# First layer of a routed feed-forward and attention kernel: form of the clearing stores, order of the x loads, and a wait ahead of the row scatters

### What is the reference?

```python
x = x + 0.5 * ffn(layernorm(x))      # 16384 tokens of 256 floats
x = x + attn(layernorm(x))
x = x + 0.5 * ffn(layernorm(x))

def ffn(xt):
    probs = softmax(xt @ w_router)                       # 32 experts
    top1 = argmax(probs); gate = probs[top1]
    pos = cumsum(onehot(top1), axis=0)[token, top1] - 1  # running count over all tokens
    accepted = pos < C                                   # C = 640
    slot = where(accepted, top1 * C + pos, E * C)
    buf = zeros(E * C + 1, H).at[slot].set(xt)
    y = (silu(buf @ w_gate) * (buf @ w_up)) @ w_down     # by expert
    return xt + where(accepted, y[slot] * gate, 0)
```

### What was edited?

Three things change in `route`. The clearing store is written as one run of 10 x 262 floats for each partition, where it was 10 rows for each partition (`fill` is also used for the second layer's slots). A quarter of x is loaded after every third clearing store instead of every second: six quarters among the stores instead of eight, the others behind them. Before its two scatters, the pair p of tiles waits until ScalarE has made the turn copies of p + 18 pairs, or all 64.

```diff
         def fill(sp, k, n):
-            rows = (slots1[0:DROP], slots2)[k].rearrange("(n p k) d -> n p k d", p=P, k=FR)
-            sp.dma_start(rows[n], BLANK[:]).then_inc(filled[k], 16)
+            rows = (slots1[0:DROP], slots2)[k].rearrange("(n p k) d -> n p (k d)", p=P, k=FR)
+            sp.dma_start(rows[n], BLANK[:].rearrange("p k d -> p (k d)")).then_inc(filled[k], 16)
...
                     for n in range(NFILL):
                         fill(sp, 0, n)
-                        if n % 2 == 1:
-                            stream.load(sp, 4 + n // 2)
-                    for q in range(4 + NFILL // 2, NQ4):
+                        if n % 3 == 0:
+                            stream.load(sp, 4 + n // 3)
+                    for q in range(4 + (NFILL + 2) // 3, NQ4):
                         if q >= 4 * XR and q % 4 == 0:
                             sp.wait_ge(tail.scattered[q // 4 - XR], 16 * TB)
                         stream.load(sp, q)
...
                             for c in chosen(S, SCATTER + u):
                                 t, lo, hi = CHOICES[c]
                                 if 2 * u < hi - lo:
+
+                                    p = NC * t + lo // CH + u
+                                    pool.wait_ge(tail.evac.sem, tail.evac.at(min(p + 18, NU)))
                                     tail.pool_scatter(pool, c, u, bound)
```

### Where does the old version spend its time?

How to read it: one execution, slowest core, us unless ns; L and a number is a source line. 1 busy time by engine, 2 the same in 40 slices (tenths; PEclk the granted TensorE clock), 3 DMA queues, 4 the chain that set the end, 5 groups by cost and what they waited for, 6 DMA issues and landing times. The chain is left out here.

```text
span 1697.8 us, 30978 instructions
## 1 busy us (share of the span) xinstructions
PE 1318.2 (78%) x10176; PEld 1240.5 (73%) x10176; DVE 1261.4 (74%) x3361; ACT 1047.3 (62%) x2230; POOL 759.2 (45%) x890
## 2 busy tenths in 40 slices
PE   3234341399999999959999998998735999999997
PEld 2222220399989989959988888887624999999997
DVE  4366464288888888847899999999853777777775
ACT  3345351367667766737777777775524777777774
POOL 0063566234433433431545777766651343434343
PEclk7567565599999999979999999998866999999999
DMA  9953222466666665636111122311123434443431
GB/s 372 394 193 130 73 82 91 138 205 216 204 217 196 205 221 177 217 129 206 39 39 55 52 80 74 92 45 48 58 69 117 126 118 146 132 149 114 158 117 35
DMA packets 147470, 234.72 MB, mean 138 GB/s; under 512 B 24077, under 2 KB 124134, under 8 KB 143216
## 3 DMA queue, kind: packets, MB, share of 16 engines
q1 hardware_dynamic: 119664, 188.24, 33.9%
q0 software_dynamic: 27648, 44.50, 7.6%
HBM read 128.51 MB, written 136.48 MB: 156 GB/s over the span
## 5 line engine op out<-in xcount | busy, mean ns | idle before, releaser
L1003 PE MATMUL ps<-xs,ws 128*128 128x320 f32 x3072 | 466.1, 311 | 2.0 <-issue 2.0
L1003 PEld LDWEIGHTS ps<-xs,ws 128*128 128x128 f32 x3072 | 456.4, 190 | 2.8 <-issue 2.8
L1003 PE MATMUL ps<-ws,hs 128*128 128x256 f32 x1920 | 268.5, 289 | 29.2 <-DVE hs L921 17.5
L823 POOL DMA_INDIRECT slots_and_rows<-x x160 | 164.9, 1031 | 275.6 <-DVE x L942 237.0
L1003 PEld LDWEIGHTS ps<-ws,hs 128*128 128x128 f32 x1920 | 239.9, 190 | 48.1 <-issue 24.8
L823 POOL DMA_INDIRECT out<-x x160 | 155.7, 973 | 258.0 <-DVE x L932 178.4
L366 POOL DMA_INDIRECT slots_and_rows<-x,r x128 | 126.9, 991 | 177.9 <-DVE x L343 90.1
L954 DVE TENSOR_TENSOR hf<-ps,sg 128x320 f32<-128x320 f32 x256 | 125.3, 489 | 97.1 <-issue 66.9
L845 ACT CAST xs<-ps 128x512 fp32r<-128x512 f32 (+1 forms) x192 | 98.5, 514 | 144.6 <-PE ps L996 135.8
L907 DVE TENSOR_TENSOR ws<-wraw,ws 128x512 fp32r<-128x512 f32 x192 | 132.5, 691 | 50.6 <-ACT ws L838 48.1
L366 POOL DMA_INDIRECT slots<-x,r x128 | 134.7, 1052 | 73.9 <-issue 39.3
(11 more groups left out here) (134 smaller groups left out, 2487.6 us busy)
## 6 DMA issues: line engine op xcount, KB each, us to landing
slots_and_rows<-blank SPq DMA_DIRECT2D x16, 1310.0 KB, 18.8
slots<-blank SPq DMA_DIRECT2D x16, 1310.0 KB
x<-slots_and_rows SPq DMA_DIRECT2D x31, 655.0 KB
x<-slots SPq DMA_DIRECT2D x31, 655.0 KB
x<-slots_and_rows SPq DMA_DIRECT2D x32, 516.0 KB, 8.7
x<-in_x SPq DMA_DIRECT2D x32, 512.0 KB, 8.8
wraw<-in_w_gate SPq DMA_DIRECT2D x64, 256.0 KB
wraw<-in_w_up SPq DMA_DIRECT2D x64, 256.0 KB
```

The lines of the kernel that those rows point to most:

```text
L823: nc.gpsimd.indirect_dma_start(out=rows, out_offset=bass.IndirectOffsetOnAxis(ap=factor(e, k, F_ID).bitcast(U32), axis=0), in_=XG[:, e % G ...
L1003: ins = pe.matmul(dst, left(a, k), right(b, k), start=(n == 0), stop=(n == len(terms) - 1))
```

### How fast was the old version?

| | |
|---|---|
| median of 3 runs | 1696.99 us |
| profiled execution, own time / span | 1699.56 / 1697.8 us |
| PE busy, whole span | 1318.2 us (78%) |
| DVE / ACT / POOL busy, whole span | 1261.4 / 1047.3 / 759.2 us |
| mean granted TensorE clock | 0.894 of full speed |
| 0 to 340 us: PE / DVE / ACT / POOL busy | 110.79 / 167.90 / 129.84 / 129.50 us |
| 0 to 310 us: DMA moved | 57.99 MB, mean 187 GB/s |

### What happened to the run time?

New time over old: 0.989, so faster.

The changed kernel takes 1676.82 us (median of 10 runs, 1673.97 to 1678.15), against 1696.69 us for the kernel before (10 runs beside it). The ratio is 0.989, 95% interval 0.9873 to 0.9907: 19.9 us faster. The profiled execution of after took 1677.47 us and has a span of 1675.6 us; that of before took 1699.56 us, 2.9 us above the median, so times taken from the two profiles differ by a little more than the medians do.

What follows compares the result with a forecast made beforehand. The prediction took route to be bound by GpSimd's scatters plus 51 us of gaps; the gap of 22.6 us shrinking to a few us and a third to a half of 28 us gave 1697 - 31 = 1666 us, range 1642 to 1690.

Steps and rivals of the forecast that it cites:

- the stage ends with the last scatter: Route stage: 128 GpSimd scatters from 93.38 to 308.1 us, 163 us of work in 215 us, the rest gaps.
- GpSimd's 51 us of gaps: GpSimd's waits in route, 33.1 us for a batch's slots and 18.1 us for ScalarE, put down to stalls in other engines.
- code or descriptors: In route, something TensorE and VectorE need was taken to get through only when a burst of scatters ends.
- The code half: In route, the possibility that code needed by TensorE and VectorE gets through only when the scatter burst ends.
- counted 0 for both: Clearing stores and load order in route: no time change, as large packets and the bytes before the first batch stay.
- The sum: Scatter gaps in route: of 51 us some 31 us go, nothing behind the stage gives them back, 1697 - 31 = 1666 us.
- the smaller gaps: GpSimd's gaps in route other than the one behind the first burst: 28 us, to lose about a third to a half.
- The 22.6 us gap behind the first burst: GpSimd's gap in route after the first burst of scatters, expected to shrink from 22.6 us to a few us.
- The other 28 us of gaps: GpSimd's remaining gaps in route, 28 us, expected to lose about a third to a half.
- The strongest other side: Stalls in route don't come from bursts; the last 18 pairs add their waits, about 1702 us; slower given 0.07.

### Why was the prediction right, and what it mis-sized?

The main cause, shown: GpSimd's scatters, issued back to back, hold up the signals by which TensorE reports that its work is done, and through them ScalarE and VectorE; the new wait breaks the bursts. With the wait alone the kernel took 1675.17 us (ratio 0.9877), with all else of the change but the wait 1697.55 us (ratio 1.001).

**What bounds the stage.** The prediction said that the stage ends with the last scatter and is 163 us of issue plus the gaps between. That held: the last scatter moved 21.1 us forward (308.1 to 287.0), the first matrix product of the next block 21.1 us (321.04 to 299.96), and the median 19.9 us.

**Where the gaps come from.** It took GpSimd's 51 us of gaps for what follows from a stall that a burst of scatters causes in the other engines. Right. With a pause after every eight scatters, one that waits for their landing and for nothing else, the longest stand-still of the turn copies fell from 25.5 us to 6.4 us, and the kernel took 1684.78 us though the pauses cost 37.9 us. With the wait loosened by six pairs, the first 32 scatters ran through again, the copies stood still for 27.95 us, and the time was that of before (1695.88 us, ratio 1.0002).

**The chain of a stall.** TensorE's timeline of before, inside the second burst, which runs from 156.9 to 177.2 us:

```profile
159.92 0.64 PE L429 MATMUL ps<-r,wr 128*32 128x128 f32 x16 [1.00 <-ACT r L390]
...
167.12 1.05 PE L420 MATMUL ps<-cf,x 128*128 128x128 f32 x4
167.97 0.42 PE L441 MATMUL ps<-cf,r 128*128 128x128 f32 x1
168.18 1.06 PE L420 MATMUL ps<-cf,x 128*128 128x128 f32 x4
180.48 1.08 PE L429 MATMUL ps<-r,wr 128*32 128x128 f32 x16 [11.23 <-ACT r L390]
```

ScalarE's copy waits for the router product (L429) and for the first of the two turns (L420):

```profile
165.18 1.09 ACT L402 ACTIVATE x<-x,r 128x256 f32<-128x256 f32 x2
179.58 0.58 ACT L383 COPY r<-ps 128x512 f32<-128x512 f32 x1 [13.30 <-remote]
```

By these lines the turns end at 168.2 and 169.2 us. An engine reports that a piece of work is done by raising a counter, a semaphore, on which the others wait. The trace's record of the turns' semaphore has the two increments at 179.60 and 179.69 us. The router product of L429, over at 160.6 us by its line, has its increment at 179.50, and the transpose of L441 at 179.63 us. All came within 0.2 us, 2.3 to 2.5 us behind the last scatter of the burst, and until then ScalarE had nothing to copy. At 205.71 to 205.86 us, 2.4 us behind the third burst, those of a product, a transpose and two turns come together again. In the first burst the router product over at 106.8 us has its increment at 138.60 us, 31.8 us later and 4.4 us behind the burst, though single turns' increments got through inside it, at 111.84 and 124.44 us: a burst does not stop every signal. A matmul's end in the profile is modelled, so the lines alone don't show whether the matmuls or only their signals were late. The Trainium skill says as much ("Perfetto Trace Analysis", the section on the lifecycle of instructions): TensorE's reported end is an estimate from the instruction's size, and the semaphore update comes after PSUM has acknowledged the bytes. The increments above agree in so far as they stand apart from the modelled ends, by 10 to 19 us in the second burst; they don't show whether PSUM's acknowledgement or the signal behind it was late.

**What it was in the burst.** The prediction left it at "code or descriptors" that get through late. The code half was wrong: with the scatters issued in their places but bounded so that they wrote no row, there was a stand-still of 13.58 us with no packet of code in it, and TensorE's increments came 11 to 19 us behind the modelled ends. That run, one execution, also clears the traffic, since 0.01 MB moved in 23 us. What is left is GpSimd's own work on an indirect DMA and the small packets that go with it, 767 in those 23 us; no run separates these two, and which resource TensorE shares with them stays open. The page "SBUF — State Buffer" of the Trainium skill, section "Who interferes with whom", has it that TensorE and ScalarE never wait on anyone at the SBUF's ports. The runs don't contradict the rule on ports, but it must not be read as "scatters cost TensorE nothing": in the second burst TensorE's increments came 10 to 19 us behind the modelled ends.

**The clearing stores and the loads.** It counted 0 for both. For the stores that is borne out by equal packet counts. For the load order it was right in total but not in detail: the first scatter started at 95.04 us instead of 93.38, behind waits of VectorE for quarters of x of up to 9.9 us, where the longest was 6.8 us between 60 and 92 us before. That is 1.7 us lost.

**The size.** The sum had 31 us, and 19.9 were measured; the time lies in the range. The term at fault is the smaller gaps. The sum had two parts. The 22.6 us gap behind the first burst was to shrink to a few us, and it became a pause of 3.9 us: that held, and it is most of the gain. The other 28 us of gaps were to lose a third to a half, 9 to 14 us; 24.4 us of pauses stand in their place, so under 4 us went. With 1.7 us lost by the later start, that makes 19 + 4 - 2 = 21 us between the two profiles. The step that failed was to take the wait for a cure of the later stalls. It only shortens them. A new stall begins in nearly every run of scatters, GpSimd runs on until the copies are less than 18 pairs ahead of it, and each pause then lasts 2 to 4.7 us:

```profile
147.06 0.97 POOL L366 DMA_INDIRECT slots_and_rows<-x,r  x1 [3.33 <-ACT r L383]
```

That is from the timeline of POOL of the changed kernel; nine such pauses stand between 124 and 239 us. Behind the last of them all 64 copies are made, and 38 scatters remain, 48.5 us at some 1.28 us each, which no pace of the copies can shorten. So the end of the copies plus that tail is the end of the stage: 238.6 + 48.5 = 287.1 us. Some luck is in the size as well: the 51 us of gaps were read from one execution, and one without the wait, but with the change's stores and loads, had 41 us.

**The strongest other side.** It was that the stalls don't come from the bursts and the wait only adds, for 1702 us. It fell: with the wait alone the kernel took 1675.17 us, and with pauses that know nothing of the copies 1684.78 us, both below before. One piece of it was right, that the last 18 pairs are held until all 64 copies are made; the tail of 38 scatters comes from that.

### What carries over to other kernels?

Where one engine issues many indirect DMAs back to back while TensorE works, look for waits without a near releaser ("remote") that end a few us behind the burst: cutting the burst with pauses can be worth more than the idle time it costs, as 128 scatters with 37.9 us of added waits still ended 13 us earlier. Profile more than one execution where the stalls can fall differently: two of kernels without the working wait had 51 and 41 us of gaps. Tie the pause to the engine that is held up and set its lead from the trace: here a lead of 18 pairs gave 20 us, a lead of 12, which lets GpSimd run six pairs further, nothing. Before rewriting an access pattern for longer runs, read the packet sizes, since the long runs may be there already.

### What did the runs show of the hardware?

- Indirect DMAs issued from GpSimd every 1.28 us held TensorE's semaphore increments back, by 10 to 19 us in two bursts of 16 and by up to 31.8 us in one of 32; they came together 2.4 us behind the end of the last one (4.4 us in the burst of 32). ScalarE's copies stood still so with 108 GB/s moved (188 to 203 us of the kernel before) and with next to nothing.
- VectorE wasn't stopped in the same way: inside the burst from 156.9 us it went on with its statistics until its own inputs ran out, with most increments on time and two of them 1.1 and 1.9 us late.
- Writing 10 x 262 floats of a partition as two dimensions or as one gave identical packets, 147470 in all with the same sizes.
